# A four-layer transformer kernel: waits for each weight in the delta layer, emptying spread over steps, and another form of the second product in the last expert layer

## The chip, the cores and the metric

One Trainium2 chip, one of its cores. The metric is the device time of one execution in microseconds; times of the kernel before and of the changed one are medians of several runs. All data are fp32.

## The reference, cut to what matters

x has 4 sequences of 1024 tokens and 256 features. Four layers follow, each added to its input, each reading the layernorm of its input:

```
# 1 delta layer, 16 heads of 64
q, k, v = x @ Wq, x @ Wk, x @ Wv;  beta = sigmoid(x @ Wbeta + b_beta);  k = k / |k|
for t:  W = W + beta_t * outer(v_t - W k_t, k_t);  o_t = W q_t
out = o @ Wout
# 2 experts (8, d_ff 1024, at most 640 tokens each): top-1 routing, relu(x @ W1) @ W2
# 3 attention, 16 heads of 64, then a projection
# 4 experts (8, d_ff 1024, at most 160 tokens each): top-1 routing by softmax(x @ gate_w + gate_b)
h = gelu(dispatch @ w1 + b1);  expert_out = h @ w2 + b2
out = gate_prob * expert_out, for the tokens that were kept
```

## The kernel before, in words

Each engine has its own program, written out by hand; they meet at semaphores. DMAs are issued from SyncE (SP), some from ScalarE, the indirect ones from GpSimd. `delta_layer`, `experts` (for layer 2), `attention_layer` and `experts` again (for layer 4) run one after the other, with barriers of all engines between them.

**The delta layer** goes through 32 blocks of 2 x 64 tokens. Its loop `steps(order)` runs s = -1 to 37 and calls each stage with block s minus the stage's lag, in the order of the list; each engine has such a list. Stage lag 0 on TensorE holds the keys (L782, matmuls of 128x512) and the queries (L790); `values` with Wv has lag 2 and the projection with Wout lag 3. Ahead of the loop SP issues (L301 to L313): two blocks of x, the constants, wbeta, bbeta (L307), Wk (L308), Wq (L309), Wv (L310), Wout (L311), 1 MB each of the last four, more constants (L312) and wr (L313). The first seven of them after x count on one semaphore `weights`; VectorE (ahead of L743), GpSimd and TensorE each wait for all seven before their loops.

Then SP empties the slots of both expert layers: 25 DMAs at L319 write zeros (128 partitions of 520 words) to memory; GpSimd's `send`, which scatters tokens to those slots, first runs at step 21 and waits for all of them. Only then does SP's own loop begin. In a step it writes a block of Gram matrices (`blocks_out`), loads tokens and residual rows, reads the Gram blocks back in another layout (`blocks_in`, for VectorE's substitution), stores the normalised rows (`store`, L365, from block 0 at step 4), waits for VectorE's `turned` and writes the inverses (L345), waits for that write and reads them back. GpSimd expands them (L402) and TensorE multiplies with the result (L759, into dl_chain).

**The expert layers.** `experts` holds per expert the rows (160 in layer 4, as 2 x 80), normalised by VectorE (L1020), turned by TensorE (L1067) and copied by VectorE (L1028). The first product (L1084) has w1 standing, 16 matmuls of 128x128 weights and 160 moving columns for 8 blocks of hidden features, two a block, in four banks in turn; ScalarE makes the gelu (L1007) and issues the weights of the expert after next. The second product (L1103) has the hidden values standing, 80 columns, and w2 moving, 256 columns: for each half of the rows one bias product (L1100) and 8 matmuls. VectorE scales by the gate's probability and adds the row (L1056), GpSimd scatters the answers to the output (L985). The profile shows each fp32 matmul as two records, each transpose as one.

The wait before the loops, on each of the three engines, and the form of the old second product:

```
            dve.wait_ge(weights, ALL_WEIGHTS)
...
                    for f in range(FT):
                        product = pe.matmul(bank[6 + j % 2][0:rp, 0:D], hid[:, f, j * rp:(j + 1) * rp],
                                            w2[u][:, f], start=(f == 0 and not biased), stop=(f == FT - 1))
```

## Time and profile before

| | us |
|---|---|
| median of 3 runs (lowest, highest) | 3028.66 (3026.42, 3029.31) |
| the profiled execution | 3025.26 |
| its span, first to last instruction | 3023.4 |
| TensorE (PE) busy | 2863.1 |
| VectorE (DVE) busy | 1663.9 |
| ScalarE (ACT) busy | 1169.5 |
| GpSimd (POOL) busy | 469.4 |

The stages, from the order of time: the delta layer to about 1040 us, the first expert layer to about 1362, attention to about 2904, the second expert layer to the end. Busy shares are means over stages with different limits; the views quoted below are of single stages. PE is TensorE's matmuls, PEld its weight loads, which may run beside them. Times are from the span's start. In brackets stands how long an engine was idle before the instruction and what ended that. "xN" counts instructions.

### The profile page before, as it was taken

To read this page: it belongs to the slowest core of one execution; us is meant where nothing else is said; L and a number is where in the kernel's file an instruction comes from. 1 tells how busy PE (TensorE), PEld (TensorE's weight loads), DVE (VectorE), ACT (ScalarE), POOL (GpSimd) and SP (SyncE) were. 2 spreads that over 40 slices of the span, in tenths; PEclk is the share of its full clock that TensorE was granted. 3 is DMA by queue.
4 is the path that set the end of the run, shared out by engine and by line. 5 is a ranking of instruction groups with operands and counts; after the bars stand their busy time and mean duration, and the time that the engine had idled before them with its cause. 6 is when DMAs were issued, how large, how long until landed. Compare 5 with 4: busy or idle time off the path is not lost. (4 is left out here: it accounts for less than half of the span.)

```text
span 3023.4 us, 75789 instructions
## 1 busy us (share of the span) xinstructions
PE 2863.1 (95%) x32180; PEld 1819.9 (60%) x32180; DVE 1663.9 (55%) x3906; ACT 1169.5 (39%) x2019; POOL 469.4 (16%) x331
## 2 busy tenths in 40 slices
PE   5999999999999499997999999999999999999979
PEld 3777777778777377774444454544545445454556
DVE  3767676677676222224566546665466654656431
ACT  2433334333333100003555535555355553555322
POOL 1232333333433301110000000010000100001011
PEclk8999999999999799998999999999999999999979
DMA  6232333323332322204000001000000000000133
GB/s 186 47 61 51 60 54 57 61 54 63 65 64 51 122 79 89 87 16 112 1 1 1 1 5 38 1 13 1 24 19 1 6 1 29 1 1 1 70 100 103
DMA packets 354928, 135.78 MB, mean 45 GB/s; under 512 B 284490, under 2 KB 342709, under 8 KB 354593
## 3 DMA queue, kind: packets, MB, share of 16 engines
q1 hardware_dynamic: 335714, 98.85, 14.5%
q10 hardware_dynamic: 13120, 20.97, 2.1%
q0 software_dynamic: 5760, 11.12, 1.1%
q8 instruction: 256, 4.19, 0.6%
q14 instruction: 78, 0.64, 0.1%
HBM read 79.58 MB, written 55.28 MB: 45 GB/s over the span
## 5 line engine op out<-in xcount | busy, mean ns | idle before, releaser
L1340 ACT ACTIVATE at_E<-at_ring,at_ntop 128x1024 f32<-128x1024 f32 x512 | 570.9, 1115 | 722.5 <-DVE at_ntop L1439 722.3
L1439 DVE TENSOR_REDUCE at_ntop<-at_ring 128x1 f32<-128x1024 f32 x512 | 602.9, 1219 | 246.2 <-PE at_ring L1720 246.2
L1720 PE MATMUL at_ring<-m_rows,at_K 64*128 64x512 f32 x2048 | 510.2, 617 | 3.0 <-ACT at_E L1340 2.6
L1757 PE MATMUL at_mix<-at_E,at_Vs 128*64 128x512 f32 x2048 | 495.9, 605 | 0.0
L1720 PEld LDWEIGHTS at_ring<-m_rows,at_K 64*128 64x128 f32 x2048 | 176.7, 186 | 331.0 <-issue 167.4
L1676 PEld LDWEIGHTS at_ring<-m_w,m_w 128*128 128x128 f32 x1016 | 174.3, 191 | 203.8 <-issue 189.7
L1676 PE MATMUL at_ring<-m_w,m_w 128*128 128x256 f32 x1016 | 288.4, 407 | 0.6 <-ACT m_w L1322 0.6
L1757 PEld LDWEIGHTS at_mix<-at_E,at_Vs 128*64 128x64 f32 x2048 | 124.2, 136 | 181.2 <-issue 156.8
L1103 PE MATMUL m_bank<-m_w,m_hid 128*128 128x256 f32 (+1 forms) x896 | 198.5, 380 | 0.7 <-DVE m_hid L1043 0.7
L1446 DVE RECIPROCAL at_rsum<-at_esum 128x2 f32<-128x2 f32 x256 | 42.2, 165 | 273.4 <-ACT at_E L1340 269.1
L1103 PEld LDWEIGHTS m_bank<-m_w,m_hid 128*128 128x128 f32 (+1 forms) x896 | 158.0, 178 | 38.1 <-issue 7.1
L1084 PE MATMUL m_bank<-m_rowsT,m_w 128*128 128x320 f32 (+1 forms) x768 | 179.8, 395 | 0.9 <-DVE m_rowsT L1028 0.9
L484 ACT ACTIVATE dl_Y<-dl_low 128x1024 f32<-128x1024 f32 x32 | 32.8, 1025 | 349.3 <-PE dl_low L782 349.3
L1084 PEld LDWEIGHTS m_bank<-m_rowsT,m_w 128*128 128x128 f32 x768 | 136.3, 195 | 42.7 <-DVE m_rowsT L1028 1.6
L392 POOL TENSOR_TENSOR dl_B<-dl_G,m_cst 128x1024 f32<-128x1024 f32 x64 | 149.6, 2359 | 42.8 <-DVE dl_G L587 42.8
L1683 PEld LDWEIGHTS at_ring<-m_w,m_w 128*128 128x128 f32 x1016 | 148.8, 191 | 10.4
L1683 PE MATMUL at_ring<-m_w,m_w 128*128 128x128 f32 x1016 | 153.6, 275 | 0.0
L603 DVE TENSOR_TENSOR dl_part<-dl_TB,dl_blk 128x1 f32<-128x1 f32 (+14 forms) x480 | 143.8, 300 | 16.0 <-DMA dl_blk<-dl_g_blocks 5.8
L1298 POOL DMA_INDIRECT slots<-at_row,at_slot_in x32 | 31.4, 982 | 713.6 <-DVE at_slot_in L1544 509.9
L1010 ACT ACTIVATE m_hid<-m_bank 128x320 f32<-128x320 f32 x64 | 28.0, 437 | 289.1 <-PE m_bank L1084 289.1
L1305 POOL TENSOR_TENSOR at_row<-at_row,at_b_o 128x2048 f32<-128x2048 f32 x4 | 18.1, 4532 | 765.4 <-DMA at_row<-x 765.4
L1056 DVE SCALAR_TENSOR_TENSOR m_ans<-m_bank,m_rows 128x256 f32<-128x256 f32 (+1 forms) x56 | 27.0, 482 | 187.1 <-PE m_bank L1103 187.1
(212 smaller groups left out, 4011.5 us busy)
## 6 DMA issues: line engine op xcount, KB each, us to landing
dl_g_blocks<-dl_G SPq DMA_DIRECT2D x64, 256.0 KB, 3.9
m_w<-L_ffn_W ACTq DMA_DIRECT2D x10, 1024.0 KB, 7.3
m_w<-L_ffn_w ACTq DMA_DIRECT2D x10, 1024.0 KB, 6.4
dl_t_blocks<-dl_TB SPq DMA_DIRECT2D x32, 256.0 KB, 2.2
slots<-dl_empty SPq DMA_DIRECT2D x25, 260.0 KB, 8.8
m_w<-L_ffn_W SPq DMA_DIRECT2D x6, 1024.0 KB, 9.8
m_w<-L_ffn_w SPq DMA_DIRECT2D x6, 1024.0 KB, 9.3
m_rows<-slots SPq DMA_DIRECT2D x8, 650.0 KB, 4.2
```

Source lines behind the costliest of these rows:

```text
L392: pool.tensor_tensor(heads(dst[:, b % 2]), heads(G[:]), by_head(cst[:, C_LVL + l * C:C_LVL + (l + 1) * C]), ALU.mult).then_inc(done, 1)
L484: act.activation(sq.rearrange("p n d -> p (n d)"), c_ps.rearrange("p i d -> p (i d)"), ACT.Square).then_inc(sq_ok, 1)
L603: dve.tensor_tensor(part[:, 0:t, 0:t], TB2[:, 0, 0:t, 0:t].rearrange("p s c -> p c s"), blk[:, 0:t, t].unsqueeze(1).broadcast_to([P, t, t] ...
L1084: product = pe.matmul(bank[2 + n % 4][:, 0:half], w1[u][:, k, f * P:(f + 1) * P], rowsT[:, k, q * half:(q + 1) * half], start=(k == 0), st ...
L1103: product = pe.matmul(bank[6 + j % 2][0:rp, 0:D], hid[:, f, j * rp:(j + 1) * rp], w2[u][:, f], start=(f == 0 and not biased), stop=(f == F ...
L1340: act.activation(E[:, i], ring[(2 * g + h) % 3][:].rearrange("p i s -> p (i s)"), ACT.Exp, bias=ntop[:, i:i + 1], accum_out=esum[:, i:i + ...
L1439: dve.tensor_reduce(ntop[:, i:i + 1], ring[(2 * g + h) % 3][:].rearrange("p i s -> p (i s)"), AX.X, ALU.max, negate=True).then_inc(ntop_ok, 1)
L1446: dve.reciprocal(rsum[:, i:i + 2], esum[:, i:i + 2]).then_inc(rsum_ok, 1)
L1676: last = pe.matmul(ps, w[:, k, a * P:(a + 1) * P], xT[b % 2][:, k, cols], start=(k == 0), stop=(k == KD - 1))
L1683: last = pe.matmul(ps, xT[b % 2][:, k, t * P:(t + 1) * P], wv[:, k, a * P:(a + 1) * P], start=(k == 0), stop=(k == KD - 1))
L1720: last = pe.matmul(ring[(2 * g + h) % 3][:, q], K[HEAD[h], n % 2, t * P:(t + 1) * P], Q[HEAD[h], n % 2, q * 512:(q + 1) * 512], start=True ...
L1757: last = pe.matmul(mix[HEAD[h], q], Vs[:, i], E[:, i, q * 512:(q + 1) * 512], start=(t == 0), stop=(t == TB - 1))
```

## The change

In the delta layer the one semaphore becomes four. Constants, wbeta and bbeta count on `cst_in`, which all three engines wait for ahead of their loops; Wk, Wq and the pair Wv, Wout have their own, and TensorE waits for them at block 0 of the stage that reads them. SP no longer issues the emptying ahead of its loop: a stage `empty_slots` of lag 0 issues pieces 2b and 2b + 1 in step b, between the store and the write of the inverses, the last in step 12.

Layer 4 calls a new function, `narrow_experts`, in place of `experts`. Its second product has w2 standing (128x128) and the 160 columns of hidden values moving, for the two halves k of the output features, 8 matmuls each, so that it comes out turned. VectorE adds b2 by feature (b2T, loaded with single words into [128, 8, 2]) into ansT. TensorE turns it back with four transposes (`turn_answers`), for expert e after the fourth block of the first product of e + 1, and VectorE then scales and adds the row as before. The first product uses three banks instead of four, and the bias products are gone. In VectorE's order the answers of e come ahead of the normalising of the rows of e + 2.

```
@@ -223,7 +223,7 @@
         g_dram = scratch("g_blocks", [2, H, 2, NQ * STEP])
         t_dram = scratch("t_blocks", [2, 2, H * 2 * NQ, SUB * SUB])
 
-        weights, state0 = sem("weights"), sem("state0")
+        cst_in, wk_in, wq_in, late_in, state0 = map(sem, ("cst_in", "wk_in", "wq_in", "late_in", "state0"))
         x_in, r_in = ([sem(f"{n}{u}") for u in range(2)] for n in ("x_in", "r_in"))
         gate_in, once_ok, numbered, base_out_ok = map(sem, ("gate_in", "once_ok", "numbered", "base_out_ok"))
         pair_sent, rest_sent = [sem(f"pair_sent{i}") for i in range(NCH // 2)], sem("rest_sent")
@@ -249,10 +249,9 @@
         nc.all_engine_barrier()
 
         ident = cst[:, C_ID:C_ID + P]
-        N_WEIGHTS = 7
-        ALL_WEIGHTS = 16 * N_WEIGHTS
         COLUMNS = 2 * (SUB - 1)
-        PIECES = sum(-(-(t.shape[0] // P) // EMPTY) for t in emptied)
+        pieces = [(t, r) for t in emptied for r in range(0, t.shape[0] // P, EMPTY)]
+        PIECES = len(pieces)
         HALF = [slice(0, C), slice(C, P)]
         TILES = [(0, 0), (1, 1), (1, 0), (0, 1)]
 
@@ -302,20 +301,23 @@
 
             load(x_ln[:, 0], 0, x_in)
             load(x_ln[:, 1], 1, x_in)
-            sp.dma_start(cst[:, 0:C_TRI], consts[:, 0:C_TRI]).then_inc(weights, 16)
-            sp.dma_start(wbeta[:], Wbeta.rearrange("(k p) n -> p k n", p=P)).then_inc(weights, 16)
-            sp.dma_start(bbeta[:], b_beta.unsqueeze(0).broadcast_to([P, H])).then_inc(weights, 16)
-            sp.dma_start(wk, Wk.rearrange("(k p) n -> p k n", p=P)).then_inc(weights, 16)
-            sp.dma_start(wq, Wq.rearrange("(k p) n -> p k n", p=P)).then_inc(weights, 16)
-            sp.dma_start(wv, Wv.rearrange("(k p) n -> p k n", p=P)).then_inc(weights, 16)
-            sp.dma_start(wout[:], Wout.rearrange("(a p) n -> p a n", p=P)).then_inc(weights, 16)
+            sp.dma_start(cst[:, 0:C_TRI], consts[:, 0:C_TRI]).then_inc(cst_in, 16)
+            sp.dma_start(wbeta[:], Wbeta.rearrange("(k p) n -> p k n", p=P)).then_inc(cst_in, 16)
+            sp.dma_start(bbeta[:], b_beta.unsqueeze(0).broadcast_to([P, H])).then_inc(cst_in, 16)
+            sp.dma_start(wk, Wk.rearrange("(k p) n -> p k n", p=P)).then_inc(wk_in, 16)
+            sp.dma_start(wq, Wq.rearrange("(k p) n -> p k n", p=P)).then_inc(wq_in, 16)
+            sp.dma_start(wv, Wv.rearrange("(k p) n -> p k n", p=P)).then_inc(late_in, 16)
+            sp.dma_start(wout[:], Wout.rearrange("(a p) n -> p a n", p=P)).then_inc(late_in, 16)
             sp.dma_start(cst[:, C_TRI:], consts[:, C_TRI:]).then_inc(gate_in, 16)
             sp.dma_start(wr[:], Wr.rearrange("(k p) n -> p k n", p=P)).then_inc(gate_in, 16)
 
             sp.wait_ge(empty_ok, 2)
-            for target in emptied:
-                held_rows = target.rearrange("(p r) d -> p r d", p=P)
-                for r in range(0, held_rows.shape[1], EMPTY):
+
+            def empty_slots(b):
+
+                for piece in range(2 * b, min(2 * b + 2, PIECES)):
+                    target, r = pieces[piece]
+                    held_rows = target.rearrange("(p r) d -> p r d", p=P)
                     sp.dma_start(held_rows[:, r:r + EMPTY], empty[:]).then_inc(emptying, 16)
 
             def tokens(b):
@@ -377,7 +379,7 @@
                                          W2[u].rearrange("(f p) d -> p f d", p=P)).then_inc(hand.w_in[u], 16)
 
             steps([(blocks_out, 1), (tokens, -2), (residual_rows, 2), (blocks_in, 1), (store, GATE),
-                   (inverses_out, 1), (inverses_in, 1), (expert_weights, 2)])
+                   (empty_slots, 0), (inverses_out, 1), (inverses_in, 1), (expert_weights, 2)])
             for i in range(NCH // 2):
                 sp.wait_ge(pair_sent[i], 32)
             sp.wait_ge(rest_sent, 16 * NCH)
@@ -458,7 +460,7 @@
                     pool.wait_ge(slot_ok, 2)
                     send_rows(NCH, NCH, rest_sent)
 
-            pool.wait_ge(weights, ALL_WEIGHTS)
+            pool.wait_ge(cst_in, 48)
             steps([(expand, 2), (expand_turned, 2), (levels, 1), (m_normalise, GATE), (keep_base, GATE), (send, SEND)])
 
         @block.scalar
@@ -738,7 +740,7 @@
             dve.memset(eps[:], LN_EPS).then_inc(state0, 1)
             dve.memset(TB2[:], 0.0).then_inc(state0, 1)
             dve.wait_ge(state0, 3)
-            dve.wait_ge(weights, ALL_WEIGHTS)
+            dve.wait_ge(cst_in, 48)
             for t in range(SUB):
                 dve.memset(TB2[:, 0, t, t:t + 1], 1.0).then_inc(state0, 1)
             dve.wait_ge(state0, 3 + SUB)
@@ -777,6 +779,8 @@
                 pe.wait_ge(xc_ok, b + 1)
                 since(pe, g_ok, b)
                 since(pe, p_ok, b)
+                if b == 0:
+                    pe.wait_ge(wk_in, 16)
                 for i in range(2):
                     for k in range(KD):
                         last = pe.matmul(c_ps[:, i], xc[:, b % NXC, k], wk[:, k, i * 512:(i + 1) * 512],
@@ -785,6 +789,8 @@
 
             def queries(b):
                 since(pe, p_ok, b)
+                if b == 0:
+                    pe.wait_ge(wq_in, 16)
                 for a in range(HP):
                     for k in range(KD):
                         last = pe.matmul(d_ps[:, a // 4, (a % 4) * P:(a % 4 + 1) * P], wq[:, k, a * P:(a + 1) * P],
@@ -827,6 +833,8 @@
                 since(pe, r_ok, b)
                 since(pe, z_ok, upto(b + 3))
                 since(pe, w_ok, b - 1)
+                if b == 0:
+                    pe.wait_ge(late_in, 32)
                 wh = wv.rearrange("p k (a h d) -> p k h a d", h=2, d=DH)
                 for h in range(2):
                     for k in range(KD):
@@ -915,7 +923,7 @@
                     last = pe.matmul(low[:, 1, first:first + n], cst[:, c:c + P], moving, start=True, stop=True)
                 last.then_inc(cn_ps, 1)
 
-            pe.wait_ge(weights, ALL_WEIGHTS)
+            pe.wait_ge(cst_in, 48)
             pe.wait_ge(state0, 3 + SUB)
             steps([(gram, 1), (values, 2), (cross, 2), (keys, 0), (recall, 2), (inverse, 2), (queries, 0), (first, 2),
                    (turn_keys, 0), (turn_x, -1), (second, 2), (answer_state, 2), (solve, 2), (m_turn, GATE), (project, 3),
@@ -1103,6 +1111,172 @@
                         product = pe.matmul(bank[6 + j % 2][0:rp, 0:D], hid[:, f, j * rp:(j + 1) * rp],
                                             w2[u][:, f], start=(f == 0 and not biased), stop=(f == FT - 1))
                     product.then_inc(a_ps, 1)
+    clear(nc, held)
+
+
+def narrow_experts(nc, name, W1, b1, W2, b2, cap, out, hand):
+
+
+
...
+        rowsN = sb("rowsN", [rp, nrow, D])
+        rowsT = sb("rowsT", [P, KD, cap])
+        hid = sb("hid", [P, 2, FT, cap])
+        ansT = sb("ansT", [P, 2, KD, cap])
+        ans = sb("ans", [rp, 2, nrow, D])
+        b2T = sb("b2T", [P, E_N, KD])
+
+        b2_in = sem("b2_in")
+        placed = [sem(f"placed{u}") for u in range(RB)]
+        rN_ok, rT_ps, rT_ok, h_ps, h_ok, t_ps, t_ok, a_ps, a_ok = map(
+            sem, ("rN_ok", "rT_ps", "rT_ok", "h_ps", "h_ok", "t_ps", "t_ok", "a_ps", "a_ok"))
+
...
+        @block.sync
+        def _(sp):
+            sp.dma_start(b2T[:], b2.rearrange("e (k p) -> p e k", p=P), allow_slow_non_contiguous=True).then_inc(b2_in, 16)
+            for u in range(ready, 3):
+                sp.dma_start(w2[u], W2[u].rearrange("(f p) d -> p f d", p=P)).then_inc(hand.w_in[u], 16)
+            for e in range(RB, E_N):
+                sp.wait_ge(placed[e % RB], 16 * nrow * (e // RB))
+                sp.dma_start(hand.rows_of(e), hand.slots_t[e]).then_inc(hand.rows_in[e % RB], 16)
...
+        @block.gpsimd
+        def _(pool):
+            for e in range(E_N):
+                for j in range(nrow):
+                    pool.wait_ge(a_ok, e * nrow + j + 1)
+                    pool.indirect_dma_start(
+                        out=out_rows, out_offset=bass.IndirectOffsetOnAxis(
+                            ap=hand.rows_of(e)[:, j, D + 3:D + 4].bitcast(I32), axis=0),
+                        in_=ans[:, e % 2, j], in_offset=None, bounds_check=B * S - 1,
+                        oob_is_err=False).then_inc(placed[e % RB], 16)
+
+        @block.scalar
+        def _(act):
+            for e in range(E_N):
+                if 1 <= e < E_N - 2:
+                    u = (e + 2) % 3
+                    act.wait_ge(t_ps, e * KD)
+                    act.dma_start(w1[u], W1[e + 2].rearrange("(k p) f -> p k f", p=P)).then_inc(hand.w_in[u], 16)
+                    act.dma_start(w2[u], W2[e + 2].rearrange("(f p) d -> p f d", p=P)).then_inc(hand.w_in[u], 16)
+                for f in range(FT):
+                    at = e * FT + f
+                    act.wait_ge(h_ps, at + 1)
+                    if e >= 2:
+                        act.wait_ge(t_ps, (e - 1) * KD)
+                    act.activation(hid[:, e % 2, f], bank[2 + at % NH][:, 0:cap], ACT.Gelu_apprx_tanh,
+                                   bias=hand.b1[:, e, f:f + 1]).then_inc(h_ok, 1)
+
+        @block.vector
+        def _(dve):
+            def normalise_rows(e):
+                dve.wait_ge(hand.rows_in[e % RB], 16 * (e // RB + 1))
+                if e:
+                    dve.wait_ge(rT_ps, e * nrow)
+                for j in range(nrow):
+                    here = hand.rows_of(e)[:, j]
+                    dve.tensor_scalar(rowsN[:, j], here[:, 0:D], here[:, D:D + 1], here[:, D + 1:D + 2],
+                                      ALU.subtract, ALU.mult).then_inc(rN_ok, 1)
+
+            def turned(e):
+                for j in range(nrow):
+                    dve.wait_ge(rT_ps, e * nrow + j + 1)
+                    if e:
+                        dve.wait_ge(h_ps, e * FT)
+                    dve.tensor_copy(rowsT[:, :, j * rp:(j + 1) * rp],
+                                    bank[j % 2][:, 0:KD * rp].rearrange("p (k t) -> p k t", k=KD)).then_inc(rT_ok, 1)
+
+            normalise_rows(0)
+            turned(0)
+            dve.wait_ge(b2_in, 16)
+            for e in range(E_N):
+                if e + 1 < E_N:
+                    normalise_rows(e + 1)
+                    turned(e + 1)
+                for k in range(KD):
+                    dve.wait_ge(t_ps, e * KD + k + 1)
+                    if e >= 2:
+                        dve.wait_ge(a_ps, e - 1)
+                    dve.tensor_scalar(ansT[:, e % 2, k], bank[6 + k][:, 0:cap], b2T[:, e, k:k + 1], None,
+                                      ALU.add).then_inc(t_ok, 1)
+                dve.wait_ge(a_ps, e + 1)
+                if e >= 2:
+                    dve.wait_ge(placed[(e - 2) % RB], 16 * nrow * ((e - 2) // RB + 1))
+                for j in range(nrow):
+                    here = hand.rows_of(e)[:, j]
+                    dve.scalar_tensor_tensor(ans[:, e % 2, j], bank[5][0:rp, j * D:(j + 1) * D],
+                                             here[:, D + 2:D + 3], here[:, 0:D], ALU.mult, ALU.add).then_inc(a_ok, 1)
+
+        @block.tensor
+        def _(pe):
+            def turn_rows(e):
+                for j in range(nrow):
+                    pe.wait_ge(rN_ok, e * nrow + j + 1)
+                    if e:
+                        pe.wait_ge(rT_ok, e * nrow)
+                    for k in range(KD):
+                        last = pe.transpose(bank[j % 2][:, k * rp:(k + 1) * rp],
+                                            rowsN[:, j, k * P:(k + 1) * P], ident[0:rp, 0:rp])
+                    last.then_inc(rT_ps, 1)
+
+            def turn_answers(e):
+                pe.wait_ge(t_ok, (e + 1) * KD)
+                if e:
+                    pe.wait_ge(a_ok, e * nrow)
+                for j in range(nrow):
+                    for k in range(KD):
+                        last = pe.transpose(bank[5][0:rp, j * D + k * P:j * D + (k + 1) * P],
+                                            ansT[:, e % 2, k, j * rp:(j + 1) * rp], ident)
+                last.then_inc(a_ps, 1)
+
+            turn_rows(0)
+            for e in range(E_N):
+                u = e % 3
+                pe.wait_ge(rT_ok, (e + 1) * nrow)
+                pe.wait_ge(hand.w_in[u], 32 * (e // 3 + 1))
+                for f in range(FT):
+                    at = e * FT + f
+                    if at >= NH:
+                        pe.wait_ge(h_ok, at - NH + 1)
+                    for k in range(KD):
+                        product = pe.matmul(bank[2 + at % NH][:, 0:cap], w1[u][:, k, f * P:(f + 1) * P],
+                                            rowsT[:, k], start=(k == 0), stop=(k == KD - 1))
+                    product.then_inc(h_ps, 1)
+                    if f == 3 and e:
+                        turn_answers(e - 1)
+                if e + 1 < E_N:
+                    turn_rows(e + 1)
+                pe.wait_ge(h_ok, (e + 1) * FT)
+                for k in range(KD):
+                    if e:
+                        pe.wait_ge(t_ok, (e - 1) * KD + k + 1)
+                    for f in range(FT):
+                        product = pe.matmul(bank[6 + k][:, 0:cap], w2[u][:, f, k * P:(k + 1) * P], hid[:, e % 2, f],
+                                            start=(f == 0), stop=(f == FT - 1))
+                    product.then_inc(t_ps, 1)
+            turn_answers(E_N - 1)
     clear(nc, held)
 
 
@@ -1807,7 +1981,7 @@
         hand = Handover(nc, ctx, "m1", cap1, slots1, C_ALL, 2, 2 * S)
         attention_layer(nc, consts, x2, WqT, WkT, WvT, bq, bk, bv, WoT, bo, out, gate_w, gate_b, w1, b1, w2,
                         cap1, slots1, hand)
-        experts(nc, "m1", w1, b1, w2, b2, cap1, out, hand)
+        narrow_experts(nc, "m1", w1, b1, w2, b2, cap1, out, hand)
         clear(nc, hand.held)
 
 
```

## Rows read from the trace of the kernel before

**Rows 1.** Windows by stage: busy PE, PEld, DVE, ACT, POOL; clock, DMA share, GB/s
```profile
0.00:1040.00 1040.00, 957.31 (x23440) 751.52 (x23440) 673.36 (x1766) 358.83 (x484) 355.80 (x224) 0.98 0.34 70
...
2905.00:3023.40 118.40, 107.78 (x576) 81.61 (x576) 17.45 (x48) 25.74 (x65) 14.62 (x16) 0.96 0.37 121
```

**Rows 2.** Order of time, 0 to 60 us: start, length, engine, instruction, idle before
```profile
4.70 0.47 SPq L307 DMA_DIRECT2D dl_bbeta<-L_attn_b_beta  x1
...
19.04 0.48 DVE L743 MEMSET dl_TB<- 128x1 f32 x16 [14.74 <-DMA dl_wout<-L_attn_Wout]
...
24.67 6.12 PE L782 MATMUL dl_low<-m_w,dl_xc 128*128 128x512 f32 x8
...
30.63 3.73 PE L790 MATMUL dl_low<-dl_xc,m_w 128*128 128x128 f32 x32
...
42.56 5.37 PE L782 MATMUL dl_low<-m_w,dl_xc 128*128 128x512 f32 x8 [2.57 <-DVE dl_PT L592]
```

**Rows 3.** Windows at the start; the last two columns are DMA share and GB/s
```profile
7.50:8.00 0.50, 0.00 (x0) 0.00 (x0) 0.00 (x0) 0.00 (x0) 0.00 (x0) 1.00 0.59 229
8.00:10.00 2.00, 0.00 (x0) 0.00 (x0) 0.00 (x0) 0.00 (x0) 0.00 (x0) 1.00 1.03 381
```

**Rows 4.** DMA issues, 0 to 10 and 0 to 80 us: count, KB each, us to landing
```profile
m_cst<-consts SPq DMA_DIRECT2D x1, 328.0 KB, 11.9
dl_x_ln<-L_attn_x SPq DMA_DIRECT2D x4, 64.0 KB, 2.3
...
slots<-dl_empty SPq DMA_DIRECT2D x25, 260.0 KB, 8.8
```

**Rows 5.** Order of time in one step of the loop, 240 to 275 us: SP's queue, TensorE
```profile
246.82 1.16 PE L759 MATMUL dl_chain<-dl_T,dl_B 64*64 64x64 f32 x64 [0.25 <-POOL dl_T L402]
...
261.52 1.11 SPq L365 DMA_DIRECT2D x<-dl_base  x2
...
267.81 0.37 SPq L345 DMA_DIRECT2D dl_t_blocks<-dl_TB  x1
```

**Rows 6.** The chain that ended last: start, length, what; one expert, then the end
```profile
2978.07 4.35 PE m_bank L1084 x32
...
2982.95 0.62 PE m_bank L1100 x2
...
2991.38 4.35 PE m_bank L1084 x32
...
3018.03 0.49 DVE m_ans L1056
...
3019.10 1.13 POOLq L939
```

**Rows 7.** Pieces for the prices: groups by form, order of time, DMA issues with landing
```profile
L1084 PEld LDWEIGHTS m_bank<-m_rowsT,m_w 128*128 128x128 f32 x256 | 38.0, 201 | 1.3 <-DVE m_rowsT L1028 0.7
...
35.31 1.10 PE L797 MATMUL dl_low<-m_cst,dl_K 128*128 128x128 f32 x8 [0.95 <-DVE dl_K L579]
...
2901.10 0.98 POOL L1298 DMA_INDIRECT slots<-at_row,at_slot_in  x1 [0.31 <-issue]
...
2915.72 0.44 PE L1067 MATMUL m_bank<-m_cst,m_rowsN 80*128 80x80 f32 x4
...
2977.90 4.51 PE L1084 MATMUL m_bank<-m_rowsT,m_w 128*128 128x160 f32 x32
...
2979.10 1.03 ACT L1007 ACTIVATE m_hid<-m_bank,m_b 128x160 f32<-128x160 f32 x3 [9.56 <-PE m_bank L1084]
...
2991.82 0.72 DVE L1020 TENSOR_SCALAR m_rowsN<-m_rows 80x256 f32<-80x256 f32 x2
...
m_b<-L_ffn_b SPq DMA_DIRECT2D x1, 32.0 KB, 10.8
...
at_b_k<-L_attn_k_b SPq DMA_DIRECT2D x1, 4.0 KB, 6.0
```

**Rows 8.** Windows: the second step's keys; the column before the last two is the clock
```profile
42.50:47.50 5.00, 4.94 (x8) 2.19 (x9) 0.00 (x0) 0.00 (x0) 3.62 (x2) 0.66 0.59 131
```

20 lines of the change are left out of this document (added).

## The prediction, made before the changed kernel was run

> **What bounds the kernel now.** I read the stretches by stage first [rows 1]. TensorE is busy for 957 of the first 1040 us (the delta layer) and for 108 of the last 118 (the second expert layer), so in both stages a microsecond counts only if TensorE loses it: as work of its own, or at a place where it sits idle. The two parts of the change aim at one of each.
>
> The second view is the order of time over the first 60 us [rows 2]. VectorE sits idle for 14.74 us until 19.04, and what ends that is the arrival of the last weight, dl_wout. Then come statistics, root, normalising and a transpose, and at 24.67 TensorE begins the first keys. Nothing before that needs more than the constants, wbeta and bbeta; the keys need Wk, the queries (30.63) Wq, and Wv and Wout are first read in the third step, after the second step's keys at 42.56. VectorE, GpSimd and TensorE all wait at the same count. So this is a wait for the wrong thing, on the path, before any other work.
>
> The third view is the chain that ended last, within the second expert layer [rows 6]. It stays on TensorE: from 2978.07 to 2991.38 one expert takes 13.31 us. Of this 4.35 us are the first product, and from 2982.95 to 2991.38, 8.43 us, the second product with its two bias products. Between them stand 0.53 us: four transposes of the next rows, then the wait for the last gelu.
>
> **The change, part one: waits by weight.** The new start waits for three loads: constants, wbeta, bbeta. The last of them is issued at 4.70 [rows 2], and a small load ahead of the weights took 2.3 us to land [rows 4], so not before 7.0. The transfer rate says where Wk's bulk begins: 229 GB/s from 7.5 to 8.0, then 381 [rows 3]; in front of it are only small packets. I take 7.8 us for the arrival, with 7.0 and 9.0 as ends. VectorE then starts 19.04 - 7.8 = 11.2 us earlier, and the keys come at 24.67 - 11.2 = 13.5. Is Wk there? It is 1.05 MB; moved one load after the other it needs 1.05 / 0.381 = 2.8 us from about 7.6, so 10.4, with a landing lag of about 1 us 11.4. Wq follows 2.8 us later, 14.2, and is needed at 30.63 - 11.2 = 19.4. Wv and Wout are in by 19.04 as before and are needed after 31.4. That the loads do go one after the other is seen on the 328 KB of constants issued behind the weights: 0.9 us of data at that rate, 11.9 us to land [rows 4]. None of the three added waits stops anything, then. Behind the one on TensorE stands its whole program, so each would cost its full length if it did. **11.2 us gained**, ends 10.0 and 12.0.
>
> Is it given back? The step loop goes from semaphore to semaphore, and no load in it is late by then, so it should shift as a whole. One thing doesn't shift rigidly: TensorE's clock. The second step's keys took 5.37 us at a granted clock of 0.66 [rows 2, 8], against 6.12 us for the first ones, and only after some work each stretch reaches the higher of the two levels (1.2 and 2.4 GHz). With three such stretches ahead of the steady loop, a rise that falls otherwise moves the time by up to 3 us either way; I count 0. The Trainium skill (TensorE: Matmul & The Clock Gate, Part 1) says that the gate's window does not start anew with the kernel; by that a shifted start would meet it at another point. No run here shows this yet, and the sum is the same without it.
>
> **Part one, the emptying.** Twenty-five DMAs of 266 KB leave the block ahead of the loop; two are issued in each of steps 0 to 12, after SP's store and before the write of the inverses. From step 4 on, SP issues the store at 261.52 for 1.11 us and then waits until 267.81 [rows 5]: 5.2 us in which two issues of 0.6 us fit with 4 us to spare. Their data, 0.53 MB, take 1.4 us at 381 GB/s, so the queue is empty before the inverses enter it. The loads that feed the substitution are issued ahead. What if that cover failed: TensorE arrives only 0.25 us before GpSimd's expanded inverse [rows 5], so every delay of the inverses beyond that would be paid in each step. In steps 0 to 3 there is no store to wait for and more room. I count 0 for thirteen steps, with +2 us as upper end and nothing below: the emptying of before (till after 30 us) hid no TensorE work. GpSimd's send waits for the last piece only in step 21.
>
> **Part two: the second product.** Now 16 products of 128x128 standing weights and 160 moving columns, in two halves, no bias products. That is the shape and number of the first product: 4.35 us [rows 6]. Removed 8.43, added 4.35: 4.08 an expert, times 8 = **32.6 us gained**.
>
> The answers must be turned back: 4 transposes of 128 moving columns. Eight such took 1.10 us [rows 7], so 0.55 an expert. Seven of them stand inside the next first product, 3.9 us lost; the eighth is in the tail. An end of 0.43 and one of 0.8 each (with the switch to and fro) give 3.0 to 5.6.
>
> Here a rule of the Trainium skill speaks against the change. The row first: on the 128x128 form of the first product the loads of weights were busy 38.0 us for 256 records, 0.148 us each [rows 7], beside matmul records of 4.35 / 32 = 0.136 us, and the chain holds nothing but those 0.136; the loads lie beside the matmuls. The skill (TensorE: Matmul & The Clock Gate, Part 3, The mechanism) states that a weight load overlaps with matmuls in flight only where the row group differs, which here it never does. The trace disagrees. What the time would be if loads did not hide is a rival below.
>
> Three banks instead of four for the first product. ScalarE issues two weight DMAs first, so its first gelu began at 2979.10, 1.2 us after the product at 2977.90, and takes about 0.4 [rows 7]. Done at 1.65, while the fourth product wants its bank at 3 x 0.544 = 1.63. About 0.1 us for each of the five experts that load: 0.5 us lost, ends 0 and 1.5. Later gelus keep pace, and the turned answers give ScalarE 0.55 us more.
>
> VectorE's order. Within an expert's first product TensorE now goes: 2.18 us, turned answers to 2.75, 2.18 us more, and at 4.9 the transposes of the next rows. VectorE, from about 2.95, writes two answers (0.49 each) [rows 6] and normalises the next rows (0.72 for both) [rows 7]: 4.65. It just fits, with 0.2 to 0.5 us. The rows themselves must have been fetched into a slot freed by the placing of the answers, which starts one stage later but still leaves over 2 us by my count. The added bias load b2T is 2048 single words; VectorE waits for it ahead of expert 1's rows. 1024 such words (b_k) landed in 6.0 us and 8192 (b1) in 10.8 [rows 7]: I estimate 6.7, so at 2907.05 + 6.7 = 2913.8, rows ready 0.8 us later, and TensorE turns them at 2915.72. Hidden with 1 us; at 10.8 it would cost 2.9.
>
> The tail. Before, the last half answer goes from product end to VectorE (3018.03) and, after its 0.49 us, to GpSimd (3019.10) [rows 6]. Now, after the product's end: bias added (0.3 with its start 0.5), transposes (0.6 with start 0.7), VectorE, first scatter, second scatter 0.98 + 0.30 = 1.28 us behind [rows 7]. That is 0.5 + 0.7 + 1.28 = 2.5 us lost, ends 2.0 and 3.2.
>
> Part two: 32.6 - 3.9 - 0.5 - 2.5 = **25.7 us gained**; 20 to 28 with all ends. The stages share nothing but the end barrier, so they add: 11.2 + 25.7 = 36.9 us. What is late next is TensorE in both places: at the start VectorE's chain from the constants, then the same steps; in the expert layer 4.35 + 0.53 + 4.35 + 0.55 = 9.8 us an expert.
>
> Against the profiled execution: span 3023.4, its own time 3025.3, so 1.9 us lie outside the span; after: 3025.3 - 36.9 = 2988.4. The median of the runs, 3028.66, is 3.4 us above that execution, so I give 3028.66 - 36.9 = **2991.8 us**.
>
> **Rivals.**
> A. The loads share the queue instead of following each other. Wk then arrives little ahead of the rest, at about 18.5 instead of 11.4, and the keys start there: gain 24.67 - 18.5 = 6.2 instead of 11.2. Total 31.9, time 2996.8. For it: they are all in flight together. Against: rows 4's late constants. Also a bbeta that lands much later than 2.3 us would look like this.
> B. In the expert layer a wait takes the place of the work removed: VectorE's answers stand ahead of the next rows, and TensorE waits for those. If the margin of 0.3 us is short by 1 us, 7 experts cost 7, and with a late b2T 2.9: gain 16, total 27, time 3001.6. For it: the margin is thin and rests on ends that are modelled. Against: each term has a row.
> C. Weight loads don't hide (the skill's rule above). Priced from rows: 32 x (0.136 + 0.148) = 9.1 us instead of 8.43: 5.3 lost over eight, 6.9 for transposes, banks and tail, so 12 us lost against 11 gained: 3029.7, no change. Only the chain's 4.35 us speaks, but plainly.
> D. The slower side: emptied slots hold up the inverses. Place: SP's queue between the store and the write at 267.81, steps 4 to 12, nine times. In the crowded start a piece took 8.8 us to land [rows 4]. If that were a piece's own length and two went one after the other, the inverses would enter at 262.6 + 17.6 = 280.2, 12.4 us late, 112 us over nine steps, less 37: 3104. It decides from 37 / 9 = 4.1 us a step, that is if two pieces hold the queue for 9.4 us from 262.6. Against: by the rate a piece is 0.7 us, and 25 at 8.8 us each would have lasted till 230.
>
> **How the numbers follow.** Forecast 0.82; A 0.07, B 0.06, C 0.02, D 0.03. The forecast's own range: gain 30 to 41 with the ends and 3 us of clock. Reaching to A and B, and with the spread of the runs shown (2 us down, 1 up): 2984 to 3002. The runs can tell about 0.2%, 6 us, from no change: faster 0.95 (forecast, A, B), same 0.02 (C), slower 0.03 (D).
>
> **What would show it.** The wait of VectorE in front of L743 ends between 7 and 9 us, on bbeta; first keys near 13.5; no TensorE wait at the keys or queries (rival A: one of some 5 us); steps of unchanged length up to the thirteenth, SP's write of the inverses where it was in the step (D: later); an expert of the last layer 9.8 us instead of 13.31, with two groups of 32 records of 4.35; no wait of TensorE for VectorE's rows (B). I would be wrong above all if the steps after the start don't shift as a whole, or if TensorE waits at one of the new semaphores of the last layer.

## The result, and the profile after

| | before | after |
|---|---|---|
| median of the runs, us (lowest, highest) | 3028.98 (3026.42, 3033.42), 4 runs | 2989.04 (2986.18, 2991.84), 4 runs |
| profiled execution, us; its span | 3025.26; 3023.4 | 2986.71; 2984.9 |

The ratio is 0.987, with a 95% interval of 0.9858 to 0.9882: 39.9 us faster by the medians; 36.9 were forecast. A second series of the changed kernel on another chip gave 2992.27 (below), 37.5 us under the kernel before beside it.

I read the same views in the same order. First the windows by stage of the changed kernel (busy PE, PEld, DVE, ACT, POOL; clock, DMA share, GB/s), with windows that end where its stages end:

```profile
0.00:1040.00 1040.00, 957.12 (x23440) 752.58 (x23440) 673.49 (x1766) 358.85 (x484) 365.76 (x234) 0.98 0.34 72
...
2889.00:2984.90 95.90, 81.59 (x576) 78.74 (x576) 22.98 (x64) 25.68 (x65) 15.64 (x17) 0.93 0.47 149
```

Against [rows 1], TensorE's work in the delta layer is the same, 957 us; it only begins earlier. In the last layer its work fell from 107.8 to 81.6 us. The count of records, 576, is equal by chance of the numbers: 256 of the first product, 256 of the second in place of the old 288 with bias products, 32 of transposed rows and 32 of turned answers.

The order of time at the start of the changed kernel (start, length, engine, instruction, idle before):

```profile
4.70 0.47 SPq L306 DMA_DIRECT2D dl_bbeta<-L_attn_b_beta  x1
...
8.28 0.48 DVE L745 MEMSET dl_TB<- 128x1 f32 x16 [3.98 <-DMA dl_bbeta<-L_attn_b_beta]
...
13.92 6.23 PE L786 MATMUL dl_low<-m_w,dl_xc 128*128 128x512 f32 x8
...
19.99 3.73 PE L796 MATMUL dl_low<-dl_xc,m_w 128*128 128x128 f32 x32
```

VectorE's wait now ends at 8.28 instead of 19.04 [rows 2], on bbeta, and the keys come at 13.92 instead of 24.67, without a wait on Wk. The DMA issues of 0 to 16 us say that the loads still went one after the other (KB each, us to landing):

```profile
m_w<-L_attn_Wk SPq DMA_DIRECT2D x1, 1024.0 KB, 6.0
m_w<-L_attn_Wq SPq DMA_DIRECT2D x1, 1024.0 KB, 8.0
m_w<-L_attn_Wv SPq DMA_DIRECT2D x1, 1024.0 KB, 10.1
dl_wout<-L_attn_Wout SPq DMA_DIRECT2D x1, 1024.0 KB, 12.6
...
dl_bbeta<-L_attn_b_beta SPq DMA_DIRECT2D x1, 8.0 KB, 3.5
```

With issues 0.5 us apart, Wk is there at 11.2, Wq at 13.7, Wv at 16.3 and Wout at 19.3; forecast were 11.4 and 14.2 for the first two.

One step of the loop, SP's queue, beside [rows 5]:

```profile
248.81 1.11 SPq L367 DMA_DIRECT2D x<-dl_base  x2
...
249.96 1.08 SPq L321 DMA_DIRECT2D slots<-dl_empty  x2
...
255.12 0.37 SPq L347 DMA_DIRECT2D dl_t_blocks<-dl_TB  x1
```

The two emptying DMAs are issued by 251.04 and the inverses at 255.12: 4.1 us spare, as forecast. The store comes 6.31 us ahead of the inverses; before it was 6.29 (261.52 to 267.81).

The chain that ended last, in the last layer: one expert from one second product to the next, and the tail.

```profile
2947.33 2.29 PE m_bank L1264 x16
2949.62 0.44 PE m_bank L1250 x4
2950.06 2.19 PE m_bank L1264 x16
2952.25 0.02 issue
2952.27 0.40 ACT m_hid L1189
2952.67 0.04 issue
2952.72 4.61 PE m_bank L1276 x32
2957.33 2.17 PE m_bank L1264 x16
...
2972.49 4.63 PE m_bank L1276 x32
...
2977.58 0.65 PE m_bank L1250 x4
...
2980.47 1.22 POOLq L1125
```

From 2947.33 to 2957.33 an expert takes 10.00 us, against 13.31 [rows 6]; the later ones, whose weights ScalarE need not issue, 9.89. Everything is TensorE save the wait for the last gelu. L1264 is the first product, L1276 the second, L1250 the turned answers.

In the kernel before, the second product of the same view was the form with w2 moving (L1103) and, ahead of each half, a bias product (L1100), of 0.62 us ahead of the first [rows 6]:

```profile
2983.57 3.61 PE m_bank L1103 x16
2987.18 0.58 PE m_bank L1100 x2
```

The second half takes 3.61 us again. So of the 8.43 us an expert 7.22 were the old product and 1.20 the bias products. Of the 3.82 us that 4.61 saves against 8.43, 1.20 are the bias products and 2.62 the other form: 9.6 and 21.0 us over eight experts. No run leaves out the bias products alone; the division goes by these rows.

### The profile page after: what moved, and what is told of

It reads as the page before. It is cut to its first block, busy times and chain, and to the rows that moved or that the text cites. A ratio compares the mean times of both kernels' runs of the same rounds, so it can differ in the third digit from the quotient of the medians.

```text
span 2984.9 us, 75805 instructions
## 1 busy us (share of the span) xinstructions
PE 2836.4 (95%) x32180; PEld 1818.0 (61%) x32180; DVE 1670.7 (56%) x3922; ACT 1169.5 (39%) x2019; POOL 470.0 (16%) x331
## 3 DMA queue, kind: packets, MB, share of 16 engines
q8 instruction: 256, 4.19, 0.6%
## 4 chain that ended last, share of the span: by engine, by line
PE 53%; DVE 1%; DMA 0%; ACT 0%; issue 0%; POOLq 0%; POOL 0%; DVEq 0%; ACTq 0%
PE at_ring L1894 17%; PE at_mix L1931 16%; PE at_ring L1850 9%; PE at_ring L1857 4%; PE at_ring L1863 4%; PE m_bank L1264 1%; PE m_bank L1276 1%; PE at_ring L1836 0%; PE at_ring L1829 0%; PE at_ring L1823 0%; DMA at_x_ln<-x 0%; PE m_bank L1250 0%; ACT m_hid L1189 0%; DVE at_row L1631 0%; DVE at_bn L1590 0%
## 5 line engine op out<-in xcount | busy, mean ns | idle before, releaser
L1092 PE MATMUL m_bank<-m_rowsT,m_w 128*128 128x320 f32 x512 | 140.9, 436 | 0.5 <-DVE m_rowsT L1036 0.5
L1111 PE MATMUL m_bank<-m_w,m_hid 128*128 128x256 f32 x640 | 139.6, 379 | 0.7 <-DVE m_hid L1051 0.7
L1111 PEld LDWEIGHTS m_bank<-m_w,m_hid 128*128 128x128 f32 x640 | 121.0, 190 | 17.3 <-issue 1.2
L786 PE MATMUL dl_low<-m_w,dl_xc 128*128 128x512 f32 x256 | 122.6, 623 | 3.1 <-DVE dl_PT L594 3.1
L609 DVE TENSOR_REDUCE dl_TB<-dl_part 128x1 f32<-128x1 f32 (+14 forms) x480 | 114.9, 239 | 16.5
```

What stands on the lines that cost most here:

```text
L786: last = pe.matmul(c_ps[:, i], xc[:, b % NXC, k], wk[:, k, i * 512:(i + 1) * 512], start=(k == 0), stop=(k == KD - 1))
L1092: product = pe.matmul(bank[2 + n % 4][:, 0:half], w1[u][:, k, f * P:(f + 1) * P], rowsT[:, k, q * half:(q + 1) * half], start=(k == 0), st ...
```

## The stages of all runs

Four marks cut every profile of this study alike: the first keys, the first fetch of rows of layer 2, the attention's first load, and the last scatter of rows to slots ahead of layer 4. In the changed kernel they are:

```profile
1040.92 1.51 SPq L387 DMA_DIRECT2D m_rows<-slots  x3
...
1352.79 0.36 SPq L1421 DMA_DIRECT2D at_x_ln<-x  x1
...
2888.51 0.98 POOL L1472 DMA_INDIRECT slots<-at_row,at_slot_in  x1 [0.30 <-issue]
```

In the table "delta" is the time of the second mark, "layer 2", "attention" and "layer 4" are differences, the last up to the end of the span. The experiments it names are told below.

| profile | first keys | delta | layer 2 | attention | layer 4 | span |
|---|---|---|---|---|---|---|
| before | 24.67 | 1054.54 | 312.06 | 1535.79 | 121.01 | 3023.4 |
| empty_only | 24.81 | 1055.93 | 312.04 | 1535.83 | 121.10 | 3024.9 |
| narrow_only | 25.52 | 1058.66 | 311.88 | 1535.67 | 96.19 | 3002.4 |
| waits_only | 13.67 | 1049.04 | 311.72 | 1535.60 | 121.04 | 3017.4 |
| start_only | 13.50 | 1047.29 | 311.83 | 1535.82 | 121.06 | 3016.0 |
| after | 13.92 | 1040.92 | 311.87 | 1535.72 | 96.39 | 2984.9 |
| after_again | 13.66 | 1045.31 | 311.92 | 1535.85 | 97.32 | 2990.4 |
| half_moving | 14.17 | 1043.71 | 311.82 | 1535.73 | 95.04 | 2986.3 |
| delay2 | 15.74 | 1047.11 | 311.87 | 1535.76 | 96.26 | 2991.0 |
| empty5 | 13.71 | 1081.68 | 311.91 | 1535.79 | 96.32 | 3025.7 |
| early | 10.27 | 1045.34 | 312.15 | 1535.83 | 96.58 | 2989.9 |
| warm_last | 14.11 | 1051.35 | 312.04 | 1535.80 | 93.91 | 2993.1 |
| both | 10.46 | 1047.84 | 312.04 | 1533.02 | 95.30 | 2988.2 |
| both_again | 10.86 | 1039.12 | 311.64 | 1532.83 | 95.31 | 2978.9 |

Two things are to be seen. Layer 2 and attention repeat within 0.5 and 0.2 us wherever their code is the same, and layer 4 within 1.2. The delta layer doesn't: after, half_moving, after_again, start_only and warm_last run the same instructions up to the second mark, and reach it at 1040.92, 1043.71, 1045.31, 1047.29 and 1051.35. One profile of it can't price an edit of 2 us there.

Part of this wandering can be placed. A mark in each step is VectorE's write of dl_G, the scaled Gram matrices. From step 4 to step 31 it takes 809.1 us in the changed kernel, 809.7 in half_moving, 812.1 in warm_last, 812.7 in after_again and 813.3 in start_only, while all five were granted a mean clock of 1.00 from 100 to 950 us. That mean leaves the clock under 2 us, and the changed kernel and start_only, 4.2 us apart, had the same. So most of this isn't the clock's; what it is stays open. From dl_G of step 31 to the second mark it is partly the clock. Windows of that stretch, in the changed kernel and in warm_last:

```profile
951.01:1040.92 89.91, 45.89 (x1264) 36.99 (x1264) 30.73 (x83) 12.17 (x18) 35.62 (x30) 0.80 0.37 107
956.20:1051.35 95.15, 50.08 (x1264) 40.32 (x1264) 30.72 (x83) 12.15 (x18) 35.11 (x30) 0.74 0.35 101
```

The same 1264 records kept TensorE busy for 4.2 us more at a mean clock of 0.74 instead of 0.80, and the stretch is 5.2 us longer. The clock doesn't tell all of it: start_only has 0.81 there and takes 92.5 us.

## The experiments

**start_only and narrow_only: each part alone.** start_only keeps the first part of the change and calls the old expert layer at the end:

```
-        narrow_experts(nc, "m1", w1, b1, w2, b2, cap1, out, hand)
+        experts(nc, "m1", w1, b1, w2, b2, cap1, out, hand)
```

narrow_only keeps the second part; all weights are waited for ahead of the loops and the 25 emptying DMAs stand ahead of SP's loop again.

> Part one alone (waits by weight, emptying in steps 0 to 12); layer 4 with the old function. Theory: the two parts share nothing, so this gives what the changed kernel's trace shows ahead of its last layer: 13.8 us of span, of which 10.8 are the earlier start and the rest stretches of TensorE at the higher clock that fell otherwise. Time 3015, bounds 3012 to 3020. Rival (the start is paid back in later steps): 3023 or more.

> Part two alone (the new function in layer 4), with one wait for all seven loads and the emptying ahead of the loop as before. Theory: 24.6 us, the last stage's part in the changed kernel's trace: time 3004, bounds 3001 to 3008; the expert period 10.0 us. Rival (the stages are not independent, for instance the clock in the last layer depends on what came before): a last stage that differs by over 1 us from the changed kernel's 94.3.

Measured: start_only 3017.77 us (ratio 0.9963, 0.9951 to 0.9975), narrow_only 3003.55 (0.9915, 0.9902 to 0.9927), the kernel before beside them 3028.30. So part one is worth 10.5 us and part two 24.75, together 35.3; forecast were 11.2 and 25.7. Layer 4 takes 96.19 us in narrow_only and 96.39 in the whole change, so it doesn't hang on what came before it. The whole change measured 39.9 and 37.5 us in its two series. The 2 to 5 us beyond the sum are not explained: the intervals reach 3.6 us to either side, and the delta layer wanders by as much.

**waits_only and empty_only: the two halves of part one.** waits_only splits the waits, but empties all slots ahead of SP's loop; empty_only empties step by step, but waits for everything first:

```
 # waits_only
-             def empty_slots(b):
+             for b in range((PIECES + 1) // 2):
 ...
-                   (empty_slots, 0), (inverses_out, 1), (inverses_in, 1), (expert_weights, 2)])
+                   (inverses_out, 1), (inverses_in, 1), (expert_weights, 2)])
 # empty_only, on VectorE, GpSimd and TensorE, ahead of their loops
+            dve.wait_ge(wk_in, 16)
+            dve.wait_ge(wq_in, 16)
+            dve.wait_ge(late_in, 32)
```

Both have the old expert layer.

> Waits by weight, but all 25 emptying DMAs ahead of SP's loop as before; old layer 4. Theory 1 (one queue, one transfer after the other): the emptying holds SP's queue until about 37 us, so the first Gram blocks, issued at about 31, land some 4 us late and the first substitution starts 2 to 3 us late: the keys still start near 13.9, but only 8 us are left at step 2; time 3018 to 3022. Theory 2 (the emptying's place is irrelevant): the same as start_only, 3015.

> Emptying in steps 0 to 12, but one wait for all seven loads as before; old layer 4. Both theories: no gain, as no TensorE work waited for the emptying in the kernel before; keys at 24.7; time 3029 within 3 us. If the write of the inverses is held up (rival D) it is slower by 9 steps' worth.

waits_only 3021.9 us (0.9981, 0.9972 to 0.999), empty_only 3027.39 (0.9996, 0.9987 to 1.0005). Alone, emptying in steps brings nothing. Alone, the early start brings 6.4 us instead of 10.5, and the profile of waits_only shows what holds it back (order of time, 13 to 48 us):

```profile
13.22 15.23 SPq L320 DMA_DIRECT2D slots<-dl_empty  x25
...
29.76 5.90 SPq L335 DMA_DIRECT2D dl_g_blocks<-dl_G  x2
...
40.77 0.38 SPq L341 DMA_DIRECT2D dl_blk<-dl_g_blocks  x1
...
43.75 0.16 DVE L604 TENSOR_TENSOR dl_part<-dl_TB,dl_blk 128x1 f32<-128x1 f32 x1 [5.46 <-DMA dl_blk<-dl_g_blocks]
...
47.63 1.97 PE L802 MATMUL dl_low<-m_cst,dl_K 128*128 128x128 f32 x8 [8.29 <-DVE dl_K L580]
```

SP is busy issuing zeros until 28.45, and the Gram blocks queue behind 6.6 MB of them: their issue takes 5.90 us, reading them back begins at 40.77 (35.49 in start_only), VectorE waits 5.46 us for them and TensorE 8.29 for VectorE, where it waits 2.74 in start_only. These matmuls (43.21 in start_only, 54.24 before) come 6.6 us earlier than before instead of 11.0, and the medians keep 6.4 and 10.5. In the kernel before, the same DMAs lay beside the wait for Wout and cost nothing. Once the start is early, their place is worth some 4 us (3021.9 against 3017.77). The prediction gave the emptying's move no value of its own; it belongs to the 11.2 us as a condition.

**empty5: the emptying five times over.** In each of the thirteen steps eight more pieces of 260 KB are written, to memory that nobody reads:

```
+                if 2 * b < PIECES:
+                    for again in range(8):
+                        sp.dma_start(more[b * 8 + again], ...).then_inc(emptying, 16)
```

> The changed kernel with eight more DMAs of 266 KB in each of steps 0 to 12, zeros to a scratch tensor, at the same place in SP's queue: five times the emptying. Issue 10 x 0.56 = 5.6 us after the store, data 2.66 MB = 7.0 us, where the cover is about 5 us. Theory (the emptying is hidden by SP's wait for the inverses, and costs what exceeds it): nothing in steps 0 to 3, about 1.5 us in each of steps 4 to 12, 14 us in all, time 3003. Rival D (pieces hold the queue for their landing time of 3 to 9 us each): 25 us or more a step, 3200. If nothing changes, the cover is larger than I read.

3027.4 us (1.0001, 0.999 to 1.0011): the whole gain is gone. By the times of dl_G, steps 0 to 3 are within 0.5 us of where they were in the changed kernel, the marks of steps 4 to 13 each come 0.8 to 6.1 us later still, 37 in all, and after the last emptying under 2 us more are lost. One such step, SP's queue:

```profile
228.90 1.11 SPq L371 DMA_DIRECT2D x<-dl_base  x2
230.05 6.49 SPq L320 DMA_DIRECT2D dl_more<-dl_empty  x8
236.57 0.94 SPq L325 DMA_DIRECT2D slots<-dl_empty  x2
237.55 0.46 SPq L351 DMA_DIRECT2D dl_t_blocks<-dl_TB  x1
242.00 0.37 SPq L359 DMA_DIRECT2D dl_TS<-dl_t_blocks  x1
```

The inverses now leave the moment SP is free, 8.65 us behind the store instead of 6.31, and enter a queue that still holds the pieces. This is rival D, made real: the place, the steps and the way to TensorE are as it said. I had expected some 1.5 us a step, 3003 in all, and it was about 4 a step: I had counted the time of SP, and not what the inverses wait for in the queue. SP reads them back once they have landed, here 4.45 us after their issue; in the same step of the changed kernel it was 2.18 (225.77 to 227.95). Two pieces leave 4.1 us spare; ten are too many.

**half_moving: can the weight loads hide?** The second product moves 80 columns instead of 160; the answers of the second half of the rows are not computed and take the values of the first half.

```
-  pe.matmul(bank[6 + k][:, 0:cap], w2[u][:, f, k * P:(k + 1) * P], hid[:, e % 2, f], ...
+  pe.matmul(bank[6 + k][:, 0:rp], w2[u][:, f, k * P:(k + 1) * P], hid[:, e % 2, f, 0:rp], ...
```

> The changed kernel, but the second product of layer 4 moves only 80 of the 160 columns past the same 128x128 standing weights (the second half of the rows gets the first half's values, so that part of the computation is left out). It measures what a weight load costs beside a short matmul. Theory (loads lie beside matmuls and have a length of their own, 0.108 us: eight loads in 0.86 us for the transposes of K): 32 records at 0.108 instead of 0.136, the product 3.7 us instead of 4.6. Rival C (loads stand in line with the matmuls): 32 x (0.067 + 0.108), 5.6 us. If loads were free: 2.4 us.

One execution, 2988.06 us. The order of time around its fourth and fifth experts:

```profile
2929.82 0.60 PE L1251 MATMUL m_bank<-m_cst,m_ansT 128*80 128x128 f32 x4
2930.26 2.34 PE L1265 MATMUL m_bank<-m_rowsT,m_w 128*128 128x160 f32 x16
...
2933.91 0.73 DVE L1200 TENSOR_SCALAR m_rowsN<-m_rows 80x256 f32<-80x256 f32 x2 [2.58 <-DMA m_rows<-slots]
2934.38 0.68 PE L1241 MATMUL m_bank<-m_cst,m_rowsN 80*128 80x80 f32 x4 [1.78 <-DVE m_rowsN L1200]
2934.89 5.27 PE L1277 MATMUL m_bank<-m_hid,m_w 128*128 128x80 f32 x32
2939.96 4.19 PE L1265 MATMUL m_bank<-m_rowsT,m_w 128*128 128x160 f32 x16
...
2947.25 3.80 PE L1277 MATMUL m_bank<-m_hid,m_w 128*128 128x80 f32 x32 [0.20 <-ACT m_hid L1189]
```

With half the columns the product takes 3.80 us instead of 4.61, not half. So at 80 columns something else than the columns sets the pace, at most 3.80 / 32 = 0.119 us a record, and at 160 columns loads and matmuls lie beside each other at 0.144. Were they in a row, as in rival C, 160 columns would take 32 x (0.136 + 0.148) = 9.1 us.

The same rows show something that wasn't the aim. A period is 9.19 us here, and once the rows of the next expert came late: VectorE waited 2.58 us for their fetch from the slots, TensorE 1.78 for VectorE, and the work after it ran at a granted clock of 0.62, 5.27 us for a product instead of 3.80 and 4.19 for the half instead of 2.46. From 2929.82 to the next turned answers, 2943.99, it is 14.17 us, 4.98 more than a period: a wait of 1.78 us cost 5.0. The chain of what ended last goes there through a scatter of answers, 4.31 us of DMA, and the fetch of rows behind it, 5.68. So layer 4 is only 1.35 us shorter than in the changed kernel, where eight times 0.81 are 6.5. That is a wait of rival B's kind with its price, and it says what is late next if an expert takes 9.2 us: the fetch of the rows.

**delay2, early: the start moved by itself.** delay2 adds two memsets of VectorE ahead of its first statistics; early issues constants, wbeta and bbeta from ScalarE's queue, so that they don't stand behind the x loads, and VectorE waits for them no longer ahead of its loop but at its first use of bbeta:

```
 # delay2
+            for i in range(2):
+                dve.memset(U[:], 0.0).then_inc(state0, 1)
+                dve.wait_ge(state0, 4 + i)
 # early
-            sp.dma_start(cst[:, 0:C_TRI], consts[:, 0:C_TRI]).then_inc(cst_in, 16)
+            act.dma_start(cst[:, 0:C_TRI], consts[:, 0:C_TRI]).then_inc(cst_in, 16)
 ...
+                if b == 0:
+                    dve.wait_ge(cst_in, 48)
                 dve.tensor_tensor(z[:], rest[:, 1, KD * P:KD * P + H], bbeta[:], ALU.add).then_inc(z_ok, 1)
 ...
-            dve.wait_ge(cst_in, 48)
```

> The changed kernel with two more memsets on VectorE ahead of its loop, which delay the first keys by some 2 us and do nothing else. Theory 1 (the clock of TensorE falls and rises by its own rhythm, so a shift of the start is not passed on rigidly): the keys of the first three steps meet another clock, single steps differ from the changed kernel's by 1 to 2 us, and the distance at the end of the delta layer is anywhere from -2 to +5 us. Theory 2 (rigid shift): about +2 us at the Gram scaling of every step, time 2991.

> The changed kernel, with one thing more: the constants, the beta weight and the beta bias are issued from ScalarE's queue ahead of its first work instead of from SyncE's, so that they no longer stand behind the x_ln load; nothing is run on an idle TensorE. In the run with both additions the first keys began at 10.46 us against 13.92 and the time was 7 us below the changed kernel's. If the early start is what gave that, the first keys begin at 10.4 to 10.6 us, take about 6 us (cold, where both had 3.68), and the start of the delta layer's steps lies 3.4 us earlier up to the attention: 2985.5 us, a ratio of 0.9856. If the clock hands it back, as the third and fourth steps' cold keys did in the run with both, the steps lie less than 1 us earlier by the fourth and the time is the changed kernel's, 2989 us within 2.

delay2 2993.97 us (0.9896, 0.988 to 0.9913), early 2992.41 (0.988, 0.9861 to 0.9898). The keys moved to 15.74 and to 10.27, 5.5 us apart; the medians differ by 1.6 and the second marks by 1.8. Neither is faster than the changed kernel, and early lies above both times that I had given for it, 2985.5 and 2989. Where it goes is seen on the first keys themselves:

```profile
15.74 5.09 PE L789 MATMUL dl_low<-m_w,dl_xc 128*128 128x512 f32 x8
```

```profile
10.27 5.44 PE L787 MATMUL dl_low<-m_w,dl_xc 128*128 128x512 f32 x8
```

The first is of delay2, the second of early; in the changed kernel they took 6.23 and, in after_again, 5.27. delay2 began 1.82 us later than the changed kernel and was 0.68 late at the queries. Against the changed kernel's first profile, early's dl_G stood 4.4 us earlier in step 0, 2.3 in the middle and 1.2 at the end. So a moved start isn't passed on rigidly: of 2 or 3 us nothing certain is left at the end, of 10.8 nearly all. What I can't tell is how much of that is the mark's own wandering.

**warm_last, both: TensorE kept busy where it would idle.** In warm_last TensorE runs products of 512 columns on constants between the attention's last product and the last layer. both has those, more of them at three other places (the start, ahead of layer 2, ahead of attention), and early's loads.

```
+            for i in range(10):
+                pe.matmul(bank[2], ident, hand.cst[:, 0:512], start=True, stop=True)
```

> The changed kernel, with ten products of 512 columns on constants, run by TensorE between the attention layer's last product and the last layer, when it has nothing else; nothing is done at the start. In the changed kernel the last layer's first product took 7.0 us cold against the 4.35 of a warm one. Theory one, the clock at that place is the only thing: if they keep the engine warm until the rows arrive, the first product takes about 4.4 us and the time is 2986.4; if the wait between the last of them and the first product is still over 1 us, as in the run with both (1.5 us, 6.29), it takes 6.3 us and the time is 2988.3. Theory two, the extra products delay the rows or the weights' transposition: slower than 2989 us by the length of ten products, up to 2.1 us each second half.

> An attempt at a faster version, on top of the changed kernel: constants, wbeta and bbeta are issued from ScalarE at 1 us instead of behind x on SP, and VectorE waits for them only at the first use of bbeta; and idle TensorE does matmuls whose result nobody reads (ahead of the first transposes, between the delta layer and layer 2, ahead of attention's first transposes, and between attention and layer 4), so that the first products after a gap meet the higher clock. Theory: keys start at about 10.1 instead of 13.9 (3.8 us); first keys 3.7 instead of 6.2 us, layer 2's first product, attention's first projections and layer 4's first product (7.0 to 4.4) 2.5 us each: 13 us in all, time 2976. Rival 1 (the clock has fallen again by the time the real work starts, after the barrier's idle 2 us): only the 3.8 us. Rival 2 (an added matmul runs over and delays the barrier): the stage after starts later.

warm_last 2991.27 us (0.9881, 0.9865 to 0.9898). Its layer 4, beside that of the changed kernel, TensorE in order of time:

```profile
2891.78 11.49 PE L1967 MATMUL at_ring<-m_cst 128*128 128x512 f32 x20
2904.79 0.68 PE L1240 MATMUL m_bank<-m_cst,m_rowsN 80*128 80x80 f32 x4 [1.51 <-DVE m_rowsN L1200]
2905.89 4.61 PE L1264 MATMUL m_bank<-m_rowsT,m_w 128*128 128x160 f32 x32 [0.42 <-DVE m_rowsT L1208]
```

```profile
2893.76 0.85 PE L1240 MATMUL m_bank<-m_cst,m_rowsN 80*128 80x80 f32 x4 [12.48 <-DVE m_rowsN L1200]
2895.03 6.99 PE L1264 MATMUL m_bank<-m_rowsT,m_w 128*128 128x160 f32 x32 [0.42 <-DVE m_rowsT L1208]
```

The first product took 4.61 us instead of 6.99, and layer 4 93.91 instead of 96.39: what the clock gives inside the stage, the stage keeps. The granted clock over this product was 1.00 instead of 0.64. The median is not lower than the changed kernel's (2986.4 or 2988.3 had been expected): the intervals reach some 5 us to either side and can't show 2.4. The profiled execution was the slowest of its four, 2994.92, with a delta layer that ended at 1051.35.

both gave 2981.68 us (0.9849, 0.9833 to 0.9866), the lowest time of all, though 2976 had been expected. To weigh it against the changed kernel directly, the two ran on one chip.

> The changed kernel once more, unaltered, as the mate on the same chip of the run with both additions. If its 2989.04 us was typical, its median lies between 2987 and 2991 and its start again has the first keys at 13.9 us; the step markers of the delta layer against those of its first profile then show how far one and the same program wanders: by the runs so far up to 6 us either way by the end of the layer.

> The version with both additions (early issue and products on an idle TensorE), repeated beside the changed kernel on one chip. The early issue alone gave nothing (2992.4 us). If the extra products are what helps, this lies 5 to 9 us below the changed kernel's run beside it, with a granted clock of about 0.986 against 0.978, and a profile shows which stretches have the higher clock. If its first result was luck, the two lie within 3 us.

after_again 2992.27 us (0.9881, 0.9865 to 0.9897), both_again 2983.03 (0.9857, 0.9839 to 0.9874), beside 3029.76 for the kernel before. The changed kernel came out just above the 2987 to 2991 that I had given for it. The two are 9.2 us apart, though one of the four executions of both_again took 2991.42 and the intervals overlap at their ends. The table of stages says where, by single profiles: attention 2.7 to 3.0 us shorter, layer 4 1.1 to 2.0, layer 2 nothing within its spread, the delta layer 6.2 in this pair. The attention's first chunks, in after_again and both_again, at a mean granted clock of 0.67 and 1.00:

```profile
1373.71 7.92 PE L1850 MATMUL at_ring<-m_w,m_w 128*128 128x256 f32 x24 [0.56 <-ACT m_w L1496]
```

```profile
1366.95 5.42 PE L1858 MATMUL at_ring<-m_w,m_w 128*128 128x256 f32 x24 [0.97 <-ACT m_w L1504]
```

At the start the first keys took 3.68 us in both and both_again. The first product of layer 4 still took 6.29 there, at a mean clock of 0.72, behind the same 1.5 us of idle time as in warm_last, where it took 4.61. Since early alone gained nothing that shows, the extra products carry the gain; how much of it the start has, the delta layer's spread (1039.12 and 1047.84 for one program) leaves open.

## Why the prediction was right, and where its terms were off

**Part one, 11.2 us: 10.5 alone.** The arrival (7.8 us) came at 8.28, a term short by 0.5 us: bbeta took 3.5 us to land, not the 2.3 of the x load. The keys (13.5) began at 13.92, 10.75 earlier. No wait on Wk, Wq, Wv or Wout; the sequential queue stood, so rival A fell. The landing lag of 1 us in Wk's term stood in no row; Wk came at 11.2 instead of 11.4, and nothing hung on it.

**The clock at the start, counted as 0 with 3 us either way.** As a mean this held, but the size was too small. Within the first two steps the shift by dl_G was 10.65 us; in the third it became 12.43, because the third step's keys took 3.70 us at a granted clock of 1.00, and 5.40 before at 0.67. At the second mark it was 13.6, and in after_again 9.2. The mean of the marks is 1056.4 for the three profiles with the late start (before, empty_only, narrow_only) and 1045.7 for the five that run the change's delta layer: 10.7 us. The wandering is 5 us either way, and goes on through the whole layer. At the start it is the clock: the profile's first record of it (ahead of which a window shows 1.00) is the rise to the full level, at 19.1 us in the changed kernel and at 16.9 in after_again, 5.2 and 3.2 us into the first keys, and these took 6.23 and 5.27 us, where 3.70 is their length at the full level. Over the five profiles that run the same first instructions they took 5.27 to 6.46 us. The Trainium skill's rule (TensorE: Matmul & The Clock Gate, Part 1, What's actually happening), that the gate's window doesn't start anew with the kernel, fits this. In the later steps it is for the most part not the clock, and in the last stretch only partly, as told under the table of stages: the prediction let only the clock bend the shift, and that was too narrow.

**The emptying, 0 to 2 us lost.** None was lost in its new place: 4.1 us spare in the step, as forecast, and empty_only's 3027.39 against 3028.30. Rival D's place and mechanism are real, by empty5, but at ten pieces a step, not at two.

**Part two, 25.7 us: 24.75 alone, 24.5 by the table** (layer 4: 121.05 for the four profiles with the old layer, 96.5 for the six with the new one and nothing else in it, half_moving not counted).
- The second product was mis-sized. I took 4.35 us, from a first product that follows other work without a gap. The second stands behind the wait for the gelu and takes 4.61, as its start isn't covered: the 4.51 that the order of time gave for the first product [rows 7] was nearer. 8.43 - 4.61 = 3.82 an expert, 30.6 us instead of 32.6.
- The turned answers cost 0.44 us each, not 0.55: 3.1 us lost instead of 3.9. In the order of time such a group has 0.60, but its start lies beside the first product.
- Three banks: the first half takes 2.29 us where ScalarE issues weights and 2.17 where not, 0.12 us each; forecast 0.1.
- The tail: from the end of the last product, 2977.11, to the end of the span 7.8 us. Before it was 5.4, from 3018.03. 2.4 us lost; forecast 2.5.
- Sum: 30.6 - 3.1 - 0.6 - 2.4 = 24.5, which is what the table has.
- An expert takes 10.00 or 9.89 us, forecast 9.8: 0.26 more in the second product, 0.12 in the bank, 0.11 less in the turned answers, and 0.46 instead of 0.53 in the wait for the gelu.
- VectorE's order held, without a wait of TensorE for rows (rival B): they were ready at 2911.59 and turned at 2912.05, 0.5 us later; 0.2 to 0.5 were forecast.

```profile
2910.87 0.72 DVE L1200 TENSOR_SCALAR m_rowsN<-m_rows 80x256 f32<-80x256 f32 x2
...
2912.05 0.44 PE L1240 MATMUL m_bank<-m_cst,m_rowsN 80*128 80x80 f32 x4
```

- b2T landed 3.3 us after its issue, not the 6.7 that I had estimated from loads that stood in a fuller queue; VectorE still waited 1.47 us for it, hidden.

**Rival C** fell: 4.61 us, not 9.1. The loads and the matmuls here have one row group, and 32 of each take 4.61 us, beside each other. The Trainium skill's rule (TensorE: Matmul & The Clock Gate, Part 3, The mechanism), that a weight load overlaps with matmuls in flight only where the row group differs, doesn't hold for this stream. The prediction left out that the same section names a second case, a load into the background weight buffer, which is pulled ahead of the matmuls as well; the overlap measured here fits it, though no run shows where these loads go.

**The total.** Forecast 36.9; 39.9 and 37.5 measured, 35.3 as the sum of the parts. The forecast lies among them. By the parts, the sum was 1.6 us too high: 0.7 in part one, 0.9 in part two. That the first series came out 2.8 us below the forecast time comes from no step of the sum and stays open; the profile of it has the second-shortest delta layer of the table, but one profile doesn't stand for the median of four. The prediction's own range, a gain of 30 to 41, was narrower than its terms: with all ends added, 2 us of emptying and 3 of clock, they give 25 to 43.

## What to carry to other kernels

A wait for everything at once is worth what VectorE or TensorE could do with the first piece; but look at once what is queued behind the loads on the issuing engine, since work that was hidden beside the old wait is on the path after it. A product's cost is to be read from a row in the same situation: one behind a wait pays its start, one in a stream doesn't. In a stage that wanders by 10 us in identical code, price an edit by marks in several profiles, or by taking it alone with intervals, and never by one pair of profiles. Look also for what a new form drops on the way: of the second product's gain, 1.20 us in 3.82 are the bias products.

## What the runs showed of the hardware that I had not expected

- The delta layer, of 64x64 matmuls with a wait every few us, ends at 1040.9 to 1051.4 us in the same code, where attention repeats within 0.2. In its middle, at a mean clock of 1.00, it still differs by 4 us.
- A wait of 1.78 us in the middle of busy products in half_moving was followed by 9 us at a mean granted clock of 0.62, nearer the lower level than the higher, and cost 3.2 us on top of itself.
- With 80 moving columns a record of standing weights of 128x128 fp32 takes 0.119 us at most; with 160 columns 0.144. Halving the columns saves 18%.
- Behind the same 1.5 us of idle time ahead of layer 4, the first product ran at a mean clock of 0.72 in one kernel (6.29 us) and of 1.00 in another (4.61).
